# NF4 weights decoded on three engines: mask sums in two row tiles of the array, and other tiles on each path

**Profiler page.** How to read it: one execution, slowest core, us unless ns; L and a number is a source line. 1 busy time by engine, 2 the same in 40 slices (tenths; PEclk the granted TensorE clock), 3 DMA queues, 4 the chain that set the end, 5 groups by cost and what they waited for, 6 DMA issues and landing times.

```text
span 209.3 us, 4643 instructions; the slowest of 8 cores (206.2 to 209.3 us)
## 1 busy us (share of the span) xinstructions
PE 200.7 (96%) x1712; PEld 152.5 (73%) x1712; DVE 193.1 (92%) x339; ACT 191.4 (91%) x374; POOL 24.8 (12%) x30
## 2 busy tenths in 40 slices
PE   7759999999999999999999999999999999999994
PEld 7659677547765684666856856657677998899994
DVE  1298979999999999999999999999999999999990
ACT  8089969999999999999999999999999999998941
POOL 1010004101021030030300200704000400000000
PEclk9967999999999999999999999999999999999999
DMA  4899515674997058893727616505000000000001
GB/s 113 257 270 358 210 41 196 276 268 61 329 330 296 0 160 346 233 337 130 281 98 295 257 54 191 211 3 200 0 3 0 3 2 3 0 2 0 3 0 53
DMA packets 7030, 30.71 MB, mean 147 GB/s; under 512 B 992, under 2 KB 1632, under 8 KB 4576
## 3 DMA queue, kind: packets, MB, share of 16 engines
q1 hardware_dynamic: 7008, 30.41, 43.0%
HBM read 30.15 MB, written 0.26 MB: 145 GB/s over the span
## 4 chain that ended last, share of the span: by engine, by line
PE 81%; ACT 10%; DMA 4%; DVE 2%; issue 2%; SPq 0%; ACTq 0%; DVEq 0%
PE code_ps L528 21%; PE proj_ps L572 13%; PE attn_ps L610 10%; PE turn_ps L508 4%; DMA kn_sb<-in_knw 4%; PE attn_ps L681 4%; ACT mask_counts L755 4%; PE proj_ps L666 3%; PE proj_ps L548 3%; PE s_ps L548 3%; PE s_ps L591 3%; PE turn_ps L666 3%; PE s_ps L666 3%; PE s_ps L603 3%; PE code_ps L532 2%; ACT chain_counts L766 2%
## 5 line engine op out<-in xcount | busy, mean ns | idle before, releaser
L528 PEld LDWEIGHTS code_ps<-ident_s,masks 128*128 128x128 f16 x960 | 57.9, 101 | 16.4 <-issue 11.3
L755 ACT ACTIVATE mask_counts<-w_nat 128x1024 int16<-128x1024 f32 (+1 forms) x63 | 63.7, 1050 | 2.2 <-DVE w_nat L946 2.0
L528 PE MATMUL code_ps<-ident_s,masks 128*128 128x128 f16 (+1 forms) x960 | 60.9, 223 | 4.0 <-DVE masks L956 4.0
L766 ACT ACTIVATE chain_counts<-w_nat 128x1024 int16<-128x1024 f32 (+2 forms) x56 | 55.8, 1026 | 0.0
L610 PE MATMUL attn_ps<-slab,ctx_sb 128*128 128x512 f32 x64 | 31.4, 600 | 0.0
L572 PE MATMUL proj_ps<-slab,xT 128*128 128x512 f32 x64 | 31.3, 596 | 0.0
L1211 POOL TENSOR_TENSOR rq<-ssq,minus_half 128x4 f32<-128x4 f32 x10 | 17.1, 1712 | 104.8 <-DVE ssq L1078 86.7
L963 DVE TENSOR_SCALAR masks<-mask_counts 128x1024 int16<-128x1024 int16 (+1 forms) x63 | 25.3, 410 | 0.3 <-PE code_ps L528 0.2
L926 DVE TENSOR_REDUCE safe<-w_nat 128x16 f32<-128x1024 f32 (+2 forms) x17 | 19.8, 1170 | 4.4 <-DMA w_nat<-in_wff 4.4
L1019 DVE SCALAR_TENSOR_TENSOR pos<-pos,term 128x1024 f32<-128x1024 f32 (+2 forms) x19 | 22.0, 1156 | 0.3 <-issue 0.3
L787 ACT ACTIVATE term<-chain_counts 128x1024 f32<-128x1024 int16 (+2 forms) x22 | 22.2, 1018 | 0.0
(11 more groups left out here) (100 smaller groups left out, 318.3 us busy)
## 6 DMA issues: line engine op xcount, KB each, us to landing
slab<-in_slabs SPq DMA_DIRECT2D x19, 1024.0 KB, 6.5
w_nat<-in_wff SPq DMA_DIRECT2D x13, 512.0 KB, 8.1
slab<-in_slabs SPq DMA_DIRECT2D x4, 256.0 KB, 10.0
w_nat<-in_wff SPq DMA_DIRECT2D x2, 480.0 KB, 10.7
w_nat<-in_wff SPq DMA_DIRECT2D x2, 384.0 KB, 7.9
ctx_sb<-in_ctxT SPq DMA_DIRECT2D x1, 256.0 KB, 9.9
x_sb<-in_x SPq DMA_DIRECT2D x1, 256.0 KB, 10.1
out<-slab SPq DMA_DIRECT2D x1, 256.0 KB, 2.0
```

What stands on the lines that cost most here:

```text
L528: mm = pe.matmul(code_bank(a, h)[:, k * P:k * P + tile_rows(c)], mask[:, at:at + P], ident_s[:, s, 0:tile_rows(c)], start=(i == 0 and k == ...
L755: act.activation(to, w, ACT.Relu, bias=bias, scale=scale).then_inc(mask_counted, 1)
L766: act.activation(chain_counts[:, n % CHAIN_RING, 0:chunk_cols(c)], chunk_ap(c), ACT.Relu, bias=bias, scale=scale)\
```

**Starting point.**

| | before |
|---|---|
| median of 3 runs | 208.7 us (208.32 to 209.79) |
| the profiled execution, its own time | 211.18 us |
| its span on the slowest core | 209.3 us |
| PE busy | 200.7 us, 96% of the span |
| DVE busy | 193.1 us, 92% |
| ACT busy | 191.4 us, 91% |
| from 100 to 140 us: PE, DVE, ACT busy | 40.00, 39.38, 39.66 us |
| chain that ended last | PE 81%, ACT 10%, DMA 4%, DVE 2%, issue 2% |
| granted TensorE clock | 0.66 of full from 10 to 20 us, 1.00 from 20 us on |

**Task.**

```python
def nf4_quant_dequant(w):                       # blocks of 64 in a row of w
    flat = w.reshape(-1, 64)
    absmax = jnp.max(jnp.abs(flat), axis=1, keepdims=True)
    normalized = flat / jnp.where(absmax == 0, 1.0, absmax)
    bounds = (NF4_CODE[:-1] + NF4_CODE[1:]) * 0.5
    idx = jnp.searchsorted(bounds, normalized)
    return (NF4_CODE[idx] * absmax).reshape(w.shape)
...
dq1, dq2, dq3 = nf4_quant_dequant(w1), nf4_quant_dequant(w2), nf4_quant_dequant(w3)
gate = jnp.einsum('bsd,hd->bsh', x, dq1)
up = jnp.einsum('bsd,hd->bsh', x, dq2)
h = jax.nn.silu(gate) * up
return jnp.einsum('bsh,dh->bsd', h, dq3)
...
x = x + cross_attention(layernorm(x), ctx)      # rmsnorm on q and k heads, softmax, output projection
x = x + ffn(layernorm(x), w1, w2, w3)
```

**Change tried.** The mask sum of a w1/w2 tile is done in two row tiles of the TensorE array: partitions 0 to 63 of a mask as weights with 64 columns of the scaled identity into one PSUM bank, partitions 64 to 127 with 64 columns into another, alternating. A bank now holds 64 rows of the weight tile for both w1 and w2, and not 128 rows of one of them. All 11 w1/w2 tiles take the mask path (8 before, and one w3 chunk of 12 blocks), all six w3 chunks the chain path (5 before, and three w1/w2 tiles), so the turns of chained w1/w2 tiles go away. Of the chain terms 13 are on ScalarE (22 before) and 29 on VectorE (34 before). The cuts of w3 and all orders of ticks and of loads are new.

```diff
+HALF = 64
...
-W3_BLOCKS = [15, 15, 16, 12, 16, 12]
+W3_BLOCKS = [15, 15, 16, 16, 15, 9]
...
-MASK_LANE = [0, 4, 6, 3, 5, 10, 2, 7, 14]
-CHAIN_LANE = [1, 12, 13, 8, 9, 11, 15, 16]
+MASK_LANE = [0, 4, 6, 1, 3, 5, 8, 10, 2, 9, 7]
+CHAIN_LANE = [12, 13, 11, 14, 15, 16]
...
-    "term_act": [[None, None, None, None, 112, 115], [None, None, None, None, None, None, 240], [270, 265, None, None,
-        293, 314], [402, 396, None, None, None, 446, 465], [None, None, None, None, 540, None, 583], [648, 638, None,
-        None, 674, 680], [None, 711, None, None, 729, 740, 745], [768, 761, None, None, 782, 784, 791]],
+    "term_act": [None, [None, None, None, None, 329, 324], [None, 384, None, None, None, None, 503], [None, None,
+        None, None, None, None, 687], [720, None, None, None, 741, 744, 754], [769, 764, None, None, 782, 784]],
...
-    "turn_w12": [None, [196, 165], None, None, None, None, None, None, [584, 618], [730, 688]],
...
+        def half_rows(t, h):
+
+            return min(HALF, tile_rows(t) - h * HALF)
...
-                    if before in MASK_LANE:
-                        sp.wait_ge(mask_ready, MASKS * (MASK_LANE.index(before) + 1))
-                    else:
-                        sp.wait_ge(w_turned, 1 + max(TURN_ORDER.index(("w12", before, m)) for m in range(2)))
+                    sp.wait_ge(mask_ready, MASKS * (MASK_LANE.index(before) + 1))
...
                 products = [0] if i == 0 else [2 * i - 1, 2 * i]
                 mask = masks[:, n % MASK_RING, :]
-                for h, (lo, hi) in enumerate(halves(c)):
+                if c < TILES:
                     if i == 0:
-                        before = 2 * a + h - CODE_BANKS
-                        if before >= 0:
-                            wait_sum_scaled(pe, before // 2, before % 2)
-                    if c < TILES:
-                        for k in range(KT):
-                            at = (2 * k + h) * P
-                            for s in products:
-                                mm = pe.matmul(code_bank(a, h)[:, k * P:k * P + tile_rows(c)], mask[:, at:at + P], ident_s[:, s, 0:tile_rows(c)],
-                                               start=(i == 0 and k == 0), stop=(i == MASKS - 1 and k == KT - 1 and s == products[-1]))
-                    else:
+                        for before in (2 * a - CODE_BANKS, 2 * a + 1 - CODE_BANKS):
+                            if before >= 0:
+                                wait_sum_scaled(pe, before // 2, before % 2)
+                    for t in range(2 * KT):
+                        for s in products:
+                            for h in range(2):
+                                lo, rows = h * HALF, half_rows(c, h)
+                                at = (2 * (t % KT) + t // KT) * P
+                                mm = pe.matmul(code_bank(a, h)[:, t * HALF:t * HALF + rows], mask[lo:lo + HALF, at:at + P],
+                                               ident_s[lo:lo + HALF, s, lo:lo + rows], start=(i == 0 and t == 0),
+                                               stop=(i == MASKS - 1 and t == 2 * KT - 1 and s == products[-1]))
+                                if h == 0 and i == MASKS - 1 and t == 2 * KT - 1 and s == products[-1]:
+                                    mm.then_inc(half_summed, 1)
+                else:
+                    for h, (lo, hi) in enumerate(halves(c)):
+                        if i == 0:
+                            before = 2 * a + h - CODE_BANKS
+                            if before >= 0:
+                                wait_sum_scaled(pe, before // 2, before % 2)
                         for s in products:
                             mm = pe.matmul(code_bank(a, h)[:, 0:hi - lo], ident_s[:, s, :], mask[:, lo:hi],
                                            start=(i == 0), stop=(i == MASKS - 1 and s == products[-1]))
-                    if h == 0 and i == MASKS - 1:
-                        mm.then_inc(half_summed, 1)
+                        if h == 0 and i == MASKS - 1:
+                            mm.then_inc(half_summed, 1)
                 mm.then_inc(mask_used, 1)
...
-            def turn_w12(c, m):
-
-                order = TURN_ORDER.index(("w12", c, m))
-                wait_chained(pe, CHAIN_LANE.index(c), SUM_STEPS - 2)
-                wait_bank(order)
-                w = chunk_ap(c)
-                turn(wT_bank(order), [w[:, (2 * k + m) * P:(2 * k + m + 1) * P] for k in range(KT)]).then_inc(w_turned, 1)
...
-            def scale_w12(c, m):
-
+            def scale_w12(c, h):
+
+                a = MASK_LANE.index(c)
                 dve.wait_ge(scale_stored, 1 + rank("store_f", c))
-                if c in MASK_LANE:
-                    a = MASK_LANE.index(c)
-                    if m == 0:
-                        dve.wait_ge(half_summed, a + 1)
-                    else:
-                        dve.wait_ge(mask_used, MASKS * (a + 1))
-                    bank = code_bank(a, m)
+                if h == 0:
+                    dve.wait_ge(half_summed, a + 1)
                 else:
-                    dve.wait_ge(w_turned, 1 + TURN_ORDER.index(("w12", c, m)))
-                    bank = wT_ps
-                rows, scale = tile_rows(c), block_scale[:, SCALE_ORDER.index(c) % SCALE_RING, m, :]
-                dve.tensor_tensor(w12T[:, m, :, c * P:c * P + rows], heads(bank[:, :])[:, :, 0:rows],
-                                  scale[:, 0:rows].unsqueeze(1).to_broadcast([P, KT, rows]), ALU.mult).then_inc(w12_done, 1)
+                    dve.wait_ge(mask_used, MASKS * (a + 1))
+                rows, lo = half_rows(c, h), h * HALF
+                summed = code_bank(a, h)[:, :].rearrange("p (m k n) -> p m k n", m=2, k=KT)[:, :, :, 0:rows]
+                scale = block_scale[:, SCALE_ORDER.index(c) % SCALE_RING, :, lo:lo + rows]
+                dve.tensor_tensor(w12T[:, :, :, c * P + lo:c * P + lo + rows], summed,
+                                  scale.unsqueeze(2).to_broadcast([P, 2, KT, rows]), ALU.mult).then_inc(w12_done, 1)
...
-                    if c < TILES:
-                        ins = dve.tensor_tensor(turned_cols(w), by_tile(side["pos"]), by_tile(side["neg"]), ALU.add)
-                    else:
-                        ins = dve.tensor_tensor(w, side["pos"], side["neg"], ALU.add)
+                    ins = dve.tensor_tensor(w, side["pos"], side["neg"], ALU.add)
```

More of the change, by code:

```diff
@@ L161 @@
 TERM_STEP = [0, 1, 2, 4, 5, 8, 9]
[L162 to L167, removed]
@@ L168 @@
-AT = {
[L169 to L173, removed]
[3 rows of a table removed]
-    "chain": [[43, 54, 63, 83, 74, None, 99, 122, None, 129, 132, 137, 142, 152], [164, 149, 158, 210, 156, 228, 175,
[5 rows of a table removed]
[L183 to L199, removed]
-    "key_weight": [2],
[L201 to L232, removed]
-    "term_act": [[None, None, None, None, 112, 115], [None, None, None, None, None, None, 240], [270, 265, None, None,
-        293, 314], [402, 396, None, None, None, 446, 465], [None, None, None, None, 540, None, 583], [648, 638, None,
-        None, 674, 680], [None, 711, None, None, 729, 740, 745], [768, 761, None, None, 782, 784, 791]],
[L236 to L239, removed]
-    "turn_w12": [None, [196, 165], None, None, None, None, None, None, [584, 618], [730, 688]],
[L241 to L245, removed]
@@ new lines @@
+LOADS = [('chunk', 0), ('small', 0), ('chunk', 12), ('ctx', 0), ('chunk', 4), ('first_slab', 0), ('chunk', 6),
+         ('first_slab', 1), ('first_slab', 2), ('x', 0), ('first_slab', 3), ('slab', 1), ('chunk', 13), ('slab', 2),
+         ('chunk', 1), ('slab', 3), ('slab', 4), ('chunk', 3), ('mask', 0), ('slab', 5), ('chunk', 11), ('chunk', 5),
+         ('slab', 7), ('slab', 6), ('chunk', 8), ('chunk', 14), ('slab', 8), ('slab', 9), ('chunk', 10), ('slab', 10),
+         ('chunk', 16), ('slab', 11), ('chunk', 7), ('slab', 12), ('slab', 13), ('slab', 14), ('chunk', 2), ('chunk',
+         9), ('chunk', 15), ('slab', 15), ('slab', 17), ('slab', 16), ('slab', 18), ('slab', 19)]
@@ new lines @@
+AT = {
+    "absmax": [0, 120, 451, 172, 14, 225, 48, 393, 280, 493, 356, 206, 8, 88, 296, 552, 475],
+    "add_attention": [645],
+    "add_eps_k": [82, 106],
+    "add_eps_q": [179, 234, 294, 348, 402, 450, 531, 581],
+    "add_mask": [[13, 23, 27, 31, 34, 41, 44, 46], [54, 60, 63, 74, 77, 85, 87, 99], [119, 127, 131, 135, 139, 142,
[4 rows of a table added]
+    "chain": [[45, 62, 79, 83, 94, 145, 113, 154, 148, 184, 161, 190, 176, 230, 239], [250, 246, 257, 318, 265, None,
[4 rows of a table added]
+    "copy_oT": [232, 295, 344, 408, 455, 529, 585, 626],
+    "copy_pT": [223, 283, 335, 387, 444, 517, 570, 619],
+    "copy_q": [173, 216, 258, 338, 395, 437, 515, 567],
+    "copy_qT": [178, 237, 290, 350, 404, 463, 534, 580],
+    "copy_v": [153, 185],
+    "count_chain": [[38, 47, 55, 86, 105, 118, 147], [166, 169, 191, 242, 254, 271, 299], [352, 359, 364, 376, 411,
```

(64 more changed lines are left out.)

**Estimate beforehand.** All three engines were full mid-kernel, and ScalarE, giving least, was to set the end: 191 us busy less 9.5, with 18 us idle, about 200 us. The forecast was 200.5 us, range 196.5 to 213.

**Outcome.** New time over old: 1.048, so slower.

The kernel after takes 219.4 us, median of 4 runs (218.46 to 220.02), against 209.25 us (208.32 to 210.24) before: a ratio of 1.048, 95% interval 1.041 to 1.055. It is 10 us slower. In some executions the cores of one die show a lower granted clock and a longer time; the times and ratios of this document leave these executions out, and of a profile with such a die the other die is read.

The account below looks back on a forecast made before the run.

Parts of the forecast that it names:

- Row tiles overlap, 30 ns a pair: TensorE mask sums: 2640 matmuls of 64 columns run as 1320 pairs at about 30 ns a pair, 40 us.
- Changes between row tiles and the whole array, 5 us: TensorE at each of some 80 masks: switching between row tiles and whole array costs a guessed 5 us.
- TensorE loses 20 us less 5: TensorE overall: shorter mask sums and dropped turns save about 20 us, less a guessed 5 us for array changes.
- VectorE 16 us less, ScalarE 9.5 us less: Chain work: VectorE nets 16 us less from fewer blocks and terms; ScalarE drops nine terms, 9 to 10 us less.
- ScalarE sets the end, near 200 us: Kernel end: ScalarE gives least; 191 us busy less 9.5, with 18 us idle, is about 200 us.
- The rival named, tiles that don't overlap, 221 us: TensorE mask matmuls pace alone at about 28 ns, 74 us against 57; end near 221 us; chance of slower 0.19.

**Why the prediction was wrong: TensorE ran out of instructions.**

The prediction said 200.5 us (196.5 to 213), from TensorE's mask sums shrinking in two overlapping row tiles and ScalarE then setting the end. The kernel took 219.4 us, 10 us over before. The step that failed is TensorE's: it was to lose 20 us less 5, and the supply of its instructions stood in the sum at nothing; it measured 11.5 us of gaps on the slowest core, and the slower clock behind them.

**The main cause is the supply of instructions to TensorE.** The change raises its instructions from 3424 to 6676, fetched in packets of 16 KB (14 before, 26 after). A stretch of masks in row tiles takes 1.04 us for 64 matmuls and their 64 weight loads, so a packet of 256 instructions lasts 2.1 us; before, 16 matmuls took 0.89 us, and a packet lasted 7.1 us. The slowest core shows seven gaps, 11.5 us in all, in which TensorE waits for no other engine. On the eight cores together there are 60 such gaps; all stand at the same place of a block of 256 TensorE instructions, and in all of them TensorE runs again 1.2 to 1.6 us after a packet of instructions has landed. That these gaps are the loss is shown by subtraction. With half of the products left out, so that the row tiles had 1408 mask matmuls of 128 columns instead of 2640 of 64, in the same orders, with the same changes of the array and nearly the same array time (64 matmuls in 1.89 us), the gaps were gone but for one of 0.7 us on one core, and the kernel took 203.2 us. And with only the number of mask matmuls raised in the kernel before (960 to 1920, same columns), a gap of 5.4 us appeared and the kernel took 218.7 us, though there part of the loss was not the gap.

An estimate for the 16.0 us between the spans of the slowest core after (217.1 us) and the slowest with half of the products left out (201.1 us): gaps 11.5 against 0; lost to the granted clock (1 - 0.961) x 217.1 = 8.5 against (1 - 0.975) x 201.1 = 5.0, so 3.4; array time 2640 x 16.25 ns = 42.9 against 704 x 59 ns = 41.5, so 1.4. Together 16.3, which leaves out that the second core waits about 2 us more for other engines.

The Trainium skill, "Runtime: NRT & Kernel Launch", section "Instruction fetch mechanics", says that instructions come in blocks of 16 KiB, 256 instructions, and that the fetch is hidden because they are issued more slowly than blocks arrive. The block size agrees with this trace: all 60 gaps stand multiples of 256 TensorE instructions apart. That it is hidden does not hold here: the slowest core has 11.5 us of gaps, and the measurement decides.

Point by point:

- *Row tiles overlap, 30 ns a pair.* Right in kind: 64 matmuls in 1.04 us are 32.5 ns a pair. 2640 of them make 43 us, forecast 40.
- *Changes between row tiles and the whole array, 5 us.* In the trace the next instruction follows the last product before a stretch of masks 96 ns later than it follows other products (525 ns against 429), and the last mask matmul of a stretch takes about 105 ns longer, 0.2 us for each of 34 stretches, 7 us. The Trainium skill, "TensorEngine Tiling (Array Packing)", "Key Properties", says that changing the tiling mode drains the engine; these 0.2 us agree. They cost the end nothing while TensorE had idle time: with half of the products left out the kernel took 203.2 us in row tiles and 203.65 us on the whole array.
- *TensorE loses 20 us less 5.* This is the step that failed. The sum priced columns and put the supply of instructions at nothing. TensorE's busy time fell by 6 us. The array work of the masks fell from about 57 us (840 x 56 ns, 120 x 43 ns and 5 us for the w3 chunk) to 50 (43 and 7, above), and the turns of 2.6 us went, but 11.5 us of gaps and the clock behind them came instead, and the chain became 85% TensorE and 6% gaps, with nothing of ScalarE.
- *VectorE 16 us less, ScalarE 9.5 us less.* Measured 11 and 11 us. Both sums started from a wrong count of the chain terms: ScalarE had 26 before and not 22, VectorE 30 and not 34. VectorE lost one term (20.1 us of terms before, 19.0 after) and not five for 4.5 us, and the adding passes gave 17.5 us (70.7 before, 53.2 after) in place of 19. ScalarE lost 13 terms and not nine; they were 14.5 us by their own durations, but its busy time counts overlapping instructions once (227.8 us of durations before, 191.4 us busy), so that 9.5 us came close by two errors that cancel. It did not matter for the outcome, as neither engine ended the chain.
- *ScalarE sets the end, near 200 us.* The number is nearly that of the kernels with half of the products left out, 203.2 and 203.65 us, but not for this reason: there ScalarE is 1% and 0% of the chain of the slowest core, with 22 to 23 us idle, and in row tiles TensorE is 83%. So no run shows ScalarE setting the end. Part of the time lies at the start, where TensorE waits 5 us for the first slab of K weights, which the new orders put ahead of ready masks. With the two matmuls that need it moved back, the kernel after took 216.4 us, 2% less by the ratios to before, though TensorE then waited 5.1 us for masks on one core.
- *The rival named, tiles that don't overlap, 221 us.* Its time came close, its mechanism did not happen.

What the row tiles gave and took: with the mask sums done again on the whole array, in the new orders, the kernel took 226.0 us, without a gap. They removed some 22 us of array work (1200 x 56 ns and 120 x 43 ns, 72 us, against 50), and the end moved by 4 us. In the orders of before, the row tiles alone made the kernel 1.6% slower.

Open: why a packet comes late. In the two longest gaps of the slowest core its packet started 5.2 and 7.1 us after TensorE had begun the 256 instructions before the gap, with the DMA engines 83% busy or more; near 185 and 188 us, with the DMA engines nearly idle (at most 0.06), it started 1.7 and 1.2 us after, and the gaps were 1.0 and 1.2 us. So the load on the DMA engines goes with the long gaps and can't be the whole cause. A kernel with the loads thinned out around the gaps was not tried.

**What to carry to other kernels.**

When a change makes matmuls shorter, count TensorE's instructions as well as its columns: with a weight load each, at 16 ns a matmul, it used 256 instructions in 2.1 us and ran dry, while at 29 ns each (3.7 us for 256) the gaps were nearly gone. No two packets of the kernel after started less than 3.2 us apart, on any core. Read the number of instruction packets and the idle time marked "issue" on every core; a gap of a few us is paid about twice here, once itself and once in the clock behind it. Two remedies follow, neither of them tried here on the full sums: spread short matmuls between long ones, or keep the moving side long.

**What the runs showed of the hardware that was not expected.**

- Matmuls of two row tiles, 64 rows x 128 columns of weights each and 64 moving columns, run at 16.25 ns each with a weight load for every one.
- A whole-array matmul of 64 moving columns takes 29 ns with its weight load, one of 128 columns 56 ns.
- The gaps of TensorE stand at one place of a block of 256 of its instructions, the same on all eight cores (60 gaps).
- In the two longest gaps the instruction packet of 16 KB takes some 0.9 to 1.1 us (4.7% of 16 engines over 1.2 us, 5.1% over 1.3 us), and TensorE resumes 1.4 us behind it (1.2 to 1.6 us in all 60 gaps).
- After a gap of 3.3 us the granted clock was 0.57 over the next 4 us. From the fastest to the slowest core the span grew by 1.9 us for each us of gap.
